# A decoder's first stage: decays moved from VectorE to GpSimd, later gate sums, earlier filter loads, filter tiles swapped

## The chip, the cores and the metric

The kernel runs on one core of a Trainium2 chip. The metric is the device time of one execution in microseconds (us). The engines are PE (TensorE), with its weight loads listed as PEld, DVE (VectorE), ACT (ScalarE), POOL (GpSimd) and SP (SyncE, which here only issues transfers). Each engine runs its own instructions in order and waits for others by semaphores. POOL also issues some transfers. All transfers are carried by the core's 16 DMA engines.

## The reference

The whole program is one decoder layer on 32 sequences of 128 positions and width 256: a delta-rule attention with filtered value paths, a cross attention, and a mixture of experts, each behind a layer norm. The change touches the first part alone, which prepares the attention:

```python
q = silu(dwconv(hs @ Wq, conv_q))        # 4 taps; k and v likewise
beta = sigmoid(hs @ Wb)
q, k = l2norm(q), l2norm(k)              # x * rsqrt(sum(x*x) + 1e-6), per head
kb = k * beta[..., None]
attn = where(strict, -(kb @ k^T), 0)     # per chunk of 32 positions
T = inv(eye(32) - attn)
paths = [dwconv(v, fir_s), dwconv(v, fir_m), dwconv(v, fir_l), delta, v]   # 3, 15 and 64 taps
gate_in = concat([hs, stats(paths)], -1)
logits = gelu(gate_in @ gW1 + gb1) @ gW2 + gb2
```

The "decays" of the kernel are beta/|k| (`beta_r`) and beta/|k|^2 (`decay`, `neg_decay`): 16 numbers for each of 128 positions and each block of four sequences. The "gate rows" are the rows of gW1 that belong to the statistics; rows that multiply the same number are added up once.

## The kernel before

The function `project_and_filter` is the first of the program's stages. Semaphores are cleared and all engines meet at its end, before `mix_paths` begins. It has two parts.

**The blocks.** The 4096 positions are taken in eight blocks of 512 (`NBLK`), n = 0 to 7. In a turn of the loop PE projects v, q and k (`projections(2)`, `(0)`, `(1)`, L523), ACT scales the first tap out of PSUM (L645), DVE adds three more taps (`convolutions`, L780) and ACT applies silu (L663). The projections have two pairs of PSUM banks, so a projection waits for the convolution two before it. POOL squares q and k (`square`, L905); PE sums the squares per head in `small_rows` (L541) and turns them (L548); DVE keeps them (`keep_squares`, L794); POOL takes the power -1/2 (`inverse_norms`, L912); then five instructions on 128x16 tiles make the decays (`decays`, L806 to L816, on DVE). PE also makes the products of k with itself (`grams`, L585), which DVE scales by the decays (`scale_grams`, L829). The result `ndG` is stored twice by SP: its diagonal 32x32 blocks (`store_blocks`, L413) and the whole (`store_grams`, L418).

SP loads the x tile of block n (`load_x`, L397) as soon as `small_rows` of block n-2 is done, then stores q and k of block n-2 and the two stores of block n-4. PE wants that tile in the projection after next. POOL meanwhile fetches the gate rows in eight transfers of 1280 KB, each added onto the same tile (`gate_rows`, L919); each waits for the one before to land. When all are in, POOL adds up the tile in three sums (`sum_gate_rows`, L924) and one scaling (L956), which makes `gate_step` 5. That tile shares its memory with `nd`, into which the stored diagonal blocks are loaded back in three pieces (`load_blocks`, L425), the first only after `gate_step` 5.

**The filters.** The three filters are done by PE in 16 chunks of 16 channels (`filters`, L598). Chunk n wants its matrices (`load_toep`, L338, two transfers) and its window of values (`load_window`, L432, four transfers). Both have two buffers, so the loads for chunk n wait for chunk n-2. Results lie in two halves of PSUM (chunk 0 and the odd chunks in one, the other even ones in the other) and have to be kept in 12 pieces by ACT (L733) or DVE (L843) before the half is used again. In the chunks of `SHARED_CHUNKS` (0, 1 and 10 to 15) an even chunk gives four pieces to DVE and eight to ACT, an odd chunk eight to DVE and four to ACT; in the others ACT keeps all. Between chunks 1 and 10 DVE inverts the 32x32 blocks by rows (L888, L892), when all three `load_blocks` have landed. In DVE's order the inversion stands between the pieces of chunk 1 and those of the next shared chunk.

At the end SP stores the inverses (L487) and loads what the next stage needs first: the Gram tile and the k and q tiles (L497, L499) into the memory of one filter matrix tile, and the inverses again (L505, eight transfers) into two stretches, one of which is the memory of the other filter matrix tile and is blanked by POOL (L975) first.

What sets the order is the order of the code on each engine; there is no planner.

## Time and profile before

| what | value |
|---|---|
| time, median of 3 runs | 1453.32 us (1452.68 to 1458.87) |
| the profiled execution's own time | 1457.75 us |
| its span, first to last instruction | 1456.0 us |
| first stage, up to the meeting of the engines | 296.65 us |
| busy in that stage: PE, DVE, ACT, POOL | 214.59, 240.43, 157.77, 104.68 us |
| DMA share in that stage, and after it | 0.76, 0.27 |
| granted TensorE clock in that stage, and after it | 0.89, 0.97 |

Times in the rows are counted from the span's start. A row of the timeline merges instructions of one line that follow each other; the bracket at its end is the idle time of the engine before it and what ended it. "DMA share" is the mean busy share of the 16 DMA engines (it can read a little over 1). The page's chain of waits ends in the last stage and does not reach back to this one, so this stage is read from timelines.

### The profile page before, as it was taken

To read this page: it belongs to the slowest core of one execution; us is meant where nothing else is said; L and a number is where in the kernel's file an instruction comes from. 1 tells how busy PE (TensorE), PEld (TensorE's weight loads), DVE (VectorE), ACT (ScalarE), POOL (GpSimd) and SP (SyncE) were. 2 spreads that over 40 slices of the span, in tenths; PEclk is the share of its full clock that TensorE was granted. 3 is DMA by queue.
4 is the path that set the end of the run, shared out by engine and by line. 5 is a ranking of instruction groups with operands and counts; after the bars stand their busy time and mean duration, and the time that the engine had idled before them with its cause. 6 is when DMAs were issued, how large, how long until landed. Compare 5 with 4: busy or idle time off the path is not lost. (4 is left out here: it accounts for less than half of the span.)

```text
span 1456.0 us, 24868 instructions
## 1 busy us (share of the span) xinstructions
PE 1285.7 (88%) x8361; PEld 974.0 (67%) x8361; DVE 926.4 (64%) x1725; ACT 637.2 (44%) x1208; POOL 529.2 (36%) x462
## 2 busy tenths in 40 slices
PE   7889556789999999759999999979989999999895
PEld 2434356678888888638777887754667777777553
DVE  7899778569999999636666566656622222222396
ACT  4444249857777777613343333322023233233223
POOL 4556500015555554513223322211334444444211
PEclk9999878889999999869999999989999999999998
DMA  5898685743333333212232222123021111111354
GB/s 115 224 230 243 161 243 165 237 113 102 102 87 87 86 101 94 88 37 77 77 106 92 70 64 66 62 88 119 0 69 62 64 62 63 62 62 66 108 169 135
DMA packets 147260, 155.04 MB, mean 106 GB/s; under 512 B 63424, under 2 KB 112160, under 8 KB 145632
## 3 DMA queue, kind: packets, MB, share of 16 engines
q1 hardware_dynamic: 132704, 120.16, 28.0%
q0 software_dynamic: 8224, 29.11, 7.8%
q10 hardware_dynamic: 6240, 4.53, 1.0%
q8 instruction: 61, 1.00, 0.3%
q14 instruction: 31, 0.25, 0.1%
HBM read 101.44 MB, written 42.86 MB: 99 GB/s over the span
## 5 line engine op out<-in xcount | busy, mean ns | idle before, releaser
L2684 DVE TENSOR_TENSOR hidden<-unit_psum,gate 128x352 f32<-128x352 f32 x71 | 37.2, 524 | 202.1 <-ACT gate L2647 202.1
L2065 POOL TENSOR_TENSOR scores<-scores,score_max 128x1024 f32<-128x1024 f32 x32 | 60.7, 1898 | 194.3 <-DVE score_max L1994 194.3
L523 PE MATMUL proj_psum<-filtered 128*128 128x512 f32 x192 | 96.4, 650 | 24.4 <-DMA filtered<-in_xT 15.0
L1919 ACT ACTIVATE scoresT<-mix_attend_psum 128x512 f32<-128x512 f32 x64 | 38.0, 597 | 178.4 <-PE mix_attend_psum L1813 178.4
L2461 POOL DMA_INDIRECT arena<-x_rows,token_of_slot x71 | 69.0, 972 | 120.1 <-PE unit_psum L2573 103.1
L598 PE MATMUL proj_psum<-window,arena 128*128 128x128 f32 x512 | 74.6, 312 | 39.5 <-issue 19.8
L2598 PE MATMUL unit_psum<-wd,hiddenT 128*128 (+1 forms) x426 | 104.0, 380 | 0.7 <-ACT hiddenT L2655 0.7
L780 DVE SCALAR_TENSOR_TENSOR filtered<-proj_psum,conv_taps,filtered 128x508 f32<-128x508 f32 (+1 forms) x144 | 95.0, 733 | 14.1 <-ACT filtered L645 14.1
L733 ACT ACTIVATE filtered<-proj_psum 32x512 f32<-32x512 f32 x144 | 84.6, 587 | 36.0 <-PE proj_psum L598 32.6
L598 PEld LDWEIGHTS proj_psum<-window,arena 128*128 128x128 f32 x512 | 72.0, 224 | 42.1 <-issue 26.8
L2579 PE MATMUL unit_psum<-wg,rowsT 128*128 x284 | 96.4, 462 | 0.7 <-ACT rowsT L2641 0.7
L2579 PE MATMUL unit_psum<-wu,rowsT 128*128 x284 | 96.8, 464 | 0.0
L2541 POOL DMA_INDIRECT outs<-unit_out,choice_of_slot x71 | 70.3, 990 | 68.7 <-DVE unit_out L2689 66.4
L2647 ACT ACTIVATE gate<-unit_psum 128x352 f32<-128x352 f32 x71 | 32.9, 464 | 129.8 <-PE unit_psum L2579 129.8
L523 PEld LDWEIGHTS proj_psum<-filtered 128*128 128x128 f32 x192 | 37.9, 208 | 67.8 <-issue 51.7
L2598 PEld LDWEIGHTS unit_psum<-wd,hiddenT 128*128 128x128 f32 (+1 forms) x426 | 75.6, 191 | 8.5 <-issue 1.0
L2579 PEld LDWEIGHTS unit_psum<-wu,rowsT 128*128 128x128 f32 x284 | 54.5, 192 | 30.6 <-issue 1.0
L1191 PEld LDWEIGHTS mix_attend_psum<-beta_r_v_to_solution,arena 128*32 128x32 f32 x1024 | 59.5, 111 | 21.9 <-issue 16.0
L1191 PE MATMUL mix_attend_psum<-beta_r_v_to_solution,arena 128*32 128x64 f32 x1024 | 69.8, 222 | 1.4 <-ACT beta_r_v_to_solution L1314 1.4
L1229 PE MATMUL mix_attend_psum<-xT_tiles,gate_w_x 128*128 128x256 f32 x256 | 66.3, 392 | 0.0
L2653 ACT ACTIVATE hiddenT<-unit_psum 128x256 f32<-128x256 f32 x71 | 27.3, 384 | 81.2 <-PE unit_psum L2588 81.2
L912 POOL TENSOR_TENSOR qk_ssq<-qk_ssq,minus_half 128x32 f32<-128x32 f32 x8 | 43.5, 5437 | 52.6 <-DVE qk_ssq L794 52.6
(285 smaller groups left out, 3104.9 us busy)
## 6 DMA issues: line engine op xcount, KB each, us to landing
neg_decay_blocks<-in_gw1s POOLq DMA_DIRECT2D x8, 1280.0 KB, 10.5
arena<-in_fir SPq DMA_DIRECT2D x32, 288.0 KB, 3.6
ndg<-filtered SPq DMA_DIRECT2D x8, 1024.0 KB, 5.8
arena<-ndg SPq DMA_DIRECT2D x16, 512.0 KB, 3.9
arena<-in_ctxT SPq DMA_DIRECT2D x16, 512.0 KB, 3.9
arena<-outs SPq DMA_DIRECT2D x32, 256.0 KB, 2.8
window<-value SPq DMA_DIRECT2D x32, 192.0 KB, 3.4
filtered<-in_xT SPq DMA_DIRECT2D x8, 512.0 KB, 5.5
```

The lines of the kernel that those rows point to most:

```text
L523: mm = pe.matmul(psum[:, pair_bank(n, p, m % 2), :], wqkv[m // KD][:, k, (m % KD) * 128:(m % KD) * 128 + 128], xT[:, u, k, :], start=(k == ...
L598: mm = pe.matmul(fir_psum[:, half_of(n), TC * w + c, :], toep[toep_of(n)][:, w, TAPW * c:TAPW * c + 128], window[:, u, :, (TC * w + c) // ...
L733: act.activation(out, kept, ACT.Copy).then_inc(kept_act[half_of(n)], 1)
L780: ins = dve.scalar_tensor_tensor(out=acc[:, :, s:L], in0=raw[:, :, 0:L - s], scalar=taps[:, c // KD, c % KD, TAPS - 1 - s:TAPS - s], in1=a ...
L912: pool.tensor_tensor(ssq[:, u, :, :], ssq[:, u, :, :], wide(wide(M.minus_half[:, 0], [128, 2 * H], 1), [128, BB, 2 * H], 1), ALU.pow).then ...
L1191: mm = pe.matmul(psum[rows, SOLVE, at:at + DV], solver[:, u, t, h, rows], xs[:, u, at:at + DV], start=True, stop=True)
L1229: mm = pe.matmul(psum[:, GATE + m // 2, at:at + P * L], gw1x[:, k, m * 128:m * 128 + 128], xT[:, k, :], start=(m % 2 == 0 and k == 0), sto ...
L2065: pool.tensor_tensor(sc[:, i % 2, t, :, :], sc[:, i % 2, t, :, :], wide(mx[:, t, :], [128, XH, L], 2), ALU.subtract).then_inc(shifted[t], 1)
L2461: return pool.indirect_dma_start(out=unit_rows(M)[:, n % 2, :], out_offset=None, in_=M.x2_dram[:, :], in_offset=bass.IndirectOffsetOnAxis( ...
L2541: pool.indirect_dma_start(out=M.outs_dram[:, :], out_offset=bass.IndirectOffsetOnAxis(ap=M.choice_of[:, n:n + 1], axis=0), in_=done[:, u, ...
L2579: mm = pe.matmul(psum[:, u, bank, 0:EH], rowsT[:, u, k, :], w[:, bass.ds(expert, 1), k, :].rearrange("p e n -> p (e n)"), start=(k == 0), ...
L2598: mm = pe.matmul(psum[:, u, DOWN, 0:D], hidT[0:HR[t], u, t, :], M.wd[0:HR[t], bass.ds(expert, 1), t, :].rearrange("p e n -> p (e n)"), sta ...
```

## The change

Five edits, all in the first stage:

- `decays(n)` goes from DVE to POOL, right behind `inverse_norms(n)` and ahead of the squares of the next block.
- The second and third sum of the gate rows and the scaling go from the start of POOL's turn n = 7 to its end, behind the last squares.
- SP's order behind the loop: the stores of block 5's diagonal blocks and of the last q and k go ahead of the wait for `gate_step` 5; the matrices and the window of chunk 2 go ahead of block 7's store, window 3 ahead of the last `load_blocks`, and the whole Gram stores of blocks 6 and 7 between later filter loads.
- `SHARED_CHUNKS` begins at 9 instead of 10.
- `toep_of(n)` is n % 2 instead of (n + 1) % 2. So chunk 15 reads the tile in which the Gram, k and q tiles of the next stage are to lie, and chunk 14 the one that is blanked. SP's loads at the end and POOL's blanking change places accordingly.

```diff
-        SHARED_CHUNKS = {0, 1, *range(10, NFC)}
+        SHARED_CHUNKS = {0, 1, *range(9, NFC)}
         def toep_of(n):
-            return (n + 1) % 2
+            return n % 2
...
             store_grams(last - 3)
+            store_blocks(last - 2)
+            store_qk(last)
+            store_grams(last - 2)
             sp.wait_ge(gate_step, 5)
             load_blocks(0, last - 2)
-            store_blocks(last - 2)
-            store_grams(last - 2)
             for g in range(2):
                 sp.wait_ge(v_kept[g], NBLK)
             load_window(0)
             load_window(1)
             store_blocks(last - 1)
+            load_toep(sp, 2)
+            load_window(2)
+            store_blocks(last)
             load_blocks(last - 2, last)
-            store_blocks(last)
-            load_toep(sp, 2)
+            load_window(3)
             load_blocks(last, NBLK)
-            load_window(2)
-            store_qk(last)
+            load_toep(sp, 3)
             store_grams(last - 1)
+            load_toep(sp, 4)
+            load_window(4)
             store_grams(last)
-            load_toep(sp, 3)
-            load_window(3)
-            for n in range(4, NFC):
+            for n in range(5, NFC):
...
-            for w in range(2):
-                sp.wait_ge(half_done[w], NFC - 1)
-            n = 2 * L
-            sp.dma_start(arena(M, 1024, 2, H * L), M.ndg_dram[0:2]...).then_inc(mix_in, 16)
-            for at, src in ((2048, M.kT_dram), (2560, M.qT_dram)): ...
             sp.wait_ge(inv_stored, 16)
             for at, blanks in ((0, 1), (3072, 2)):
                 sp.wait_ge(mix_blank, blanks)
...
+            for w in range(2):
+                sp.wait_ge(half_done[w], NFC)
+            n = 2 * L
+            sp.dma_start(arena(M, 1024, 2, H * L), M.ndg_dram[0:2]...).then_inc(mix_in, 16)
+            for at, src in ((2048, M.kT_dram), (2560, M.qT_dram)): ...
...
         @block.vector
-            def decays(n): ...
-                if n >= 2:
-                    decays(n - 2)
-            decays(last - 1)
-            decays(last)
         @block.gpsimd
+            def decays(n):
+                pool.wait_ge(tanh_done, n + 1)
+                pool.wait_ge(norms_done, n + 1)
+                if n >= 2:
+                    for g in range(2):
+                        pool.wait_ge(gram_scaled[g], n - 1)
+                ...  five instructions, each waiting for the one it reads
             for n in range(NBLK):
-                if n == 7: sum_gate_rows(2, 2); sum_gate_rows(1, 3); ... tensor_scalar(M.gw1s ...)
                 if n >= 1:
                     inverse_norms(n - 1)
+                    decays(n - 1)
                 if n == 2:
                     gate_rows(3)
                 square(0)(n)
                 square(1)(n)
                 if n <= 5:
                     gate_rows((1, 2, 4, 5, 6, 7)[n])
                 if n == 6:
                     pool.wait_ge(gate_in, 16 * NBLK)
                     sum_gate_rows(4, 1)
+                if n == 7: sum_gate_rows(2, 2); sum_gate_rows(1, 3); ... tensor_scalar(M.gw1s ...)
             inverse_norms(NBLK - 1)
+            decays(NBLK - 1)
...
-                pool.wait_ge(half_done[w], NFC)
+                pool.wait_ge(half_done[w], NFC - 1)
             pool.memset(arena(M, 3072, 1024), 0.0).then_inc(mix_blank, 1)
```

Three places show the order on an engine. On POOL, at turns 6 and 7, before (the tile `neg_decay_blocks` holds the gate rows there; `filtered` the squares; `qk_ssq` the norms):

```order
L912 TENSOR_TENSOR qk_ssq<-qk_ssq,minus_half 128x32
L905 TENSOR_TENSOR filtered<-filtered 128x1024 x2
L924 TENSOR_TENSOR neg_decay_blocks<-neg_decay_blocks 80x2048
L924 TENSOR_TENSOR neg_decay_blocks<-neg_decay_blocks 80x1024
L924 TENSOR_TENSOR neg_decay_blocks<-neg_decay_blocks 80x512
L956 TENSOR_SCALAR gw1s<-neg_decay_blocks,stat_scale 80x512
L912 TENSOR_TENSOR qk_ssq<-qk_ssq,minus_half 128x32
L905 TENSOR_TENSOR filtered<-filtered 128x1024 x2
L912 TENSOR_TENSOR qk_ssq<-qk_ssq,minus_half 128x32
```

and in the changed kernel, from the first sum on:

```order
L922 TENSOR_TENSOR neg_decay_blocks<-neg_decay_blocks 80x2048
L889 TENSOR_TENSOR qk_ssq<-qk_ssq,minus_half 128x32
L901 TENSOR_SCALAR tanh_beta<-tanh_beta 128x16
L903 COPY rq<-qk_ssq 128x16
L905 TENSOR_TENSOR beta_r<-tanh_beta,qk_ssq 128x16
L908 TENSOR_TENSOR decay<-beta_r,qk_ssq 128x16
L911 TENSOR_SCALAR neg_decay<-decay 128x16
L882 TENSOR_TENSOR filtered<-filtered 128x1024 x2
L922 TENSOR_TENSOR neg_decay_blocks<-neg_decay_blocks 80x1024
L922 TENSOR_TENSOR neg_decay_blocks<-neg_decay_blocks 80x512
L966 TENSOR_SCALAR gw1s<-neg_decay_blocks,stat_scale 80x512
L889 TENSOR_TENSOR qk_ssq<-qk_ssq,minus_half 128x32
```

The power of block 6, its decays and the last squares now stand ahead of the last two sums and the scaling, and these ahead of the power of block 7.

On SP, behind the loop over the blocks, from the first `load_blocks` (80x4096) to the first window, before:

```order
L425 DMA neg_decay_blocks<-nd 80x4096
L413 DMA nd<-filtered 32x16x32 x4
L418 DMA ndg<-filtered 128x4x512
L432 DMA window<-value 32x512
L432 DMA window<-value 64x512
L432 DMA window<-value 96x512 x2
```

and in the changed kernel:

```order
L413 DMA nd<-filtered 32x16x32 x4
L404 DMA qT<-filtered 128x2x512
L404 DMA kT<-filtered 128x2x512
L418 DMA ndg<-filtered 128x4x512
L425 DMA neg_decay_blocks<-nd 80x4096
L432 DMA window<-value 32x512
L432 DMA window<-value 64x512
L432 DMA window<-value 96x512 x2
```

The first `load_blocks`, with its wait for `gate_step` 5, has moved from two stores ahead of the window to directly ahead of it.

On SP at the end of the stage, before:

```order
L487 DMA inv<-inverses 128x4096
L497 DMA arena<-ndg 128x2x512
L499 DMA arena<-kT 128x2x256
L499 DMA arena<-qT 128x2x256
L505 DMA arena<-inv 32x8x32 x8
```

and in the changed kernel:

```order
L489 DMA inv<-inverses 128x4096
L500 DMA arena<-inv 32x8x32 x8
L506 DMA arena<-ndg 128x2x512
L508 DMA arena<-kT 128x2x256
L508 DMA arena<-qT 128x2x256
```

The three tile loads have moved behind the eight loads of the inverses, which wait for the store of the inverses to land.

## Rows read from the trace of the kernel before

**Rows 1.** Stretch of the blocks: busy us by engine, PEclk, DMA share, GB/s.
```profile
64.00:140.00 76.00, 67.41 (x323) 33.14 (x322) 70.88 (x114) 34.66 (x53) 41.87 (x17) 0.96 0.92 229
```

**Rows 2.** Waits of PE, 60 to 146: waiter, awaited, total, times, longest.
```profile
PE proj_psum L523 <- DMA filtered<-in_xT: 4.4, 2, 3.8
PE proj_psum L585 <- DVE filtered L829: 3.2, 3, 1.1
```

**Rows 3.** Transfers issued between 84.0 and 86.3: size, us from issue to landing.
```profile
neg_decay_blocks<-in_gw1s POOLq DMA_DIRECT2D x1, 1280.0 KB, 13.3
filtered<-in_xT SPq DMA_DIRECT2D x1, 512.0 KB, 12.0
```

**Rows 4.** Timeline of PE: start, us, instruction, idle before.
```profile
134.23 3.70 PE L523 MATMUL proj_psum<-filtered 128*128 128x512 f32 x8 [0.64 <-DMA filtered<-in_xT]
...
151.35 6.71 PE L523 MATMUL proj_psum<-filtered 128*128 128x512 f32 x8 [6.13 <-DVE filtered L780]
...
175.29 3.87 PE L598 MATMUL proj_psum<-window,arena 128*128 128x128 f32 x32 [1.00 <-issue]
184.50 5.59 PE L598 MATMUL proj_psum<-window,arena 128*128 128x128 f32 x32 [5.34 <-ACT filtered L733]
```

**Rows 5.** Timeline of DVE.
```profile
137.29 1.22 DVE L806 TENSOR_SCALAR tanh_beta<-tanh_beta 128x16 f32<-128x16 f32 x1
...
145.11 2.21 DVE L816 TENSOR_SCALAR neg_decay<-decay 128x16 f32<-128x16 f32 x1
...
196.47 0.35 DVE L888 TENSOR_TENSOR arena<-inverses,neg_decay_blocks 128x62 f32<-128x62 f32 x2
...
264.04 2.85 DVE L843 COPY filtered<-proj_psum 32x512 f32<-32x512 f32 x4 [13.43 <-PE proj_psum L598]
...
288.57 5.71 DVE L843 COPY filtered<-proj_psum 32x512 f32<-32x512 f32 x8 [1.35 <-PE proj_psum L598]
```

**Rows 6.** Timeline of POOL, blocks 6 and 7.
```profile
136.59 3.74 POOL L905 TENSOR_TENSOR filtered<-filtered 128x1024 f32<-128x1024 f32 x2
140.30 8.33 POOL L924 TENSOR_TENSOR neg_decay_blocks<-neg_decay_blocks 80x2048 f32<-80x2048 f32 x3
...
155.29 5.44 POOL L912 TENSOR_TENSOR qk_ssq<-qk_ssq,minus_half 128x32 f32<-128x32 f32 x1 [4.99 <-DVE qk_ssq L794]
```

**Rows 7.** Groups of POOL by form, whole span: count, busy us, mean ns, idle.
```profile
L2073 POOL TENSOR_TENSOR ln_inverse_std<-ln_mean_var,minus_half 128x2 f32<-128x2 f32 x16 | 11.5, 717 | 44.0 <-DVE ln_mean_var L2033 44.0
...
L1540 POOL TENSOR_TENSOR beta_r_v_to_solution<-value,beta_r 128x256 f32<-128x256 f32 x12 | 7.1, 614 | 9.8 <-PE mix_attend_psum L1203 9.8
...
L924 POOL TENSOR_TENSOR neg_decay_blocks<-neg_decay_blocks 80x1024 f32<-80x1024 f32 x1 | 2.4, 2375 | 0.1
L956 POOL TENSOR_SCALAR gw1s<-neg_decay_blocks,stat_scale 80x512 f32<-80x512 f32 x1 | 1.6, 1574 | 0.1
L924 POOL TENSOR_TENSOR neg_decay_blocks<-neg_decay_blocks 80x512 f32<-80x512 f32 x1 | 1.3, 1267 | 0.1
...
L2426 POOL IOTA rank<- 128x8 f32 x1 | 0.1, 140 | 0.0
```

**Rows 8.** Timeline of SP: start, us that the issues took.
```profile
167.89 6.04 SPq L432 DMA_DIRECT2D window<-value  x8
...
281.47 0.53 SPq L487 DMA_DIRECT2D inv<-inverses  x1
...
289.58 3.97 SPq L505 DMA_DIRECT2D arena<-inv  x8
```

**Rows 9.** First `load_blocks`, issued at 150.33: size, us to landing.
```profile
neg_decay_blocks<-nd SPq DMA_DIRECT2D x1, 1280.0 KB, 8.0
```

**Rows 10.** Third `load_blocks`, issued at 185.78: size, us to landing.
```profile
neg_decay_blocks<-nd SPq DMA_DIRECT2D x1, 256.0 KB, 5.0
```

**Rows 11.** Timeline of ACT: the filter pieces of chunks 3 to 11.
```profile
213.01 58.76 ACT L733 ACTIVATE filtered<-proj_psum 32x512 f32<-32x512 f32 x96 [9.07 <-PE proj_psum L598]
```

**Rows 12.** Timeline of all engines: first PE instruction of the next stage.
```profile
296.69 0.61 PE L1171 MATMUL mix_attend_psum<-arena 128*96 128x96 f32 x2 [8.22 <-PEq L132]
```

50 lines of the change are left out of this document (22 added, 28 removed).

## The prediction

> **What bounds the kernel now.** The chain of waits on the page ends in the last stage and says nothing of this one, so I read the first 297 us by sums over a stretch, then PE's waits, then the transfers that end them, then the timelines. The stage falls into three parts with different limits.
>
> In the blocks no engine alone is the limit. From 64 to 140 us PE is busy 67.4 of 76, DVE 70.9, and the DMA engines 0.92 of the time [rows 1]. PE's idle time there is ended by the transfer of an x tile (4.4 us) and by DVE's scaling of the Grams (3.2 us) [rows 2]. The longest x wait has a plain cause: a gate transfer issued just after 84.0 took 13.3 us to land and the x tile issued two microseconds behind it 12.0 [rows 3], so both landed within a microsecond of each other, near 98. The x tile waited for the gate rows.
>
> In the last turn DVE is the limit. The decays of block 5, five instructions on 16 columns, lasted from 137.29 to 147.32 [rows 5], while POOL did its sums from 140.30 on [rows 6]; PE then waited 6.13 us for a convolution and its projection took 6.71 us where the one at 134.23 had taken 3.70 [rows 4].
>
> In the filters ACT keeps pieces without a pause from 213.01 for 58.76 us, 96 pieces of 0.61 [rows 11], while DVE inverts from 196.47 to 250.61 (264.04 less its 13.43 idle) [rows 5] without a gap. After it SP closes the stage with one serial chain: store of the inverses at 281.47, its landing and eight loads from 289.58 [rows 8], next stage at 296.69 [rows 12].
>
> **The decays on POOL.** The trace shows no plain POOL instruction of 16 columns. Below, an iota on eight columns takes 0.14 us; above, a power on two columns 0.72 [rows 7]: five cost 0.7 to 3.6 us. Between 256 columns at 0.61 [rows 7] and 1024 at 1.87 (half of 3.74) [rows 6] a column costs 1.64 ns, so 16 columns come to 0.22; five of them and four waits of 0.1 like those before the sums [rows 7] make 1.5. I take 1.5; the row of 256 columns is the same kind of instruction.
>
> That POOL took 10 us of DVE's time for this argues for the move. The Trainium skill, GPSIMD Engine Reference, section 4.1 (Engine selection), speaks against it: elementwise work belongs on VectorE, POOL being about twice as slow with two inputs. By that rule the five would cost about twice an undisturbed DVE's, some 1.7 us, which is an estimate from that page and would add 0.2 a turn.
>
> **Part 1, up to the projection at 134.23: no change.** DVE loses its decays, so the 3.2 us for which PE waited on the scaling go. But the time so won runs into transfers that are busy 0.92 of this stretch: the same gate rows, x tiles and stores have to pass, and only 0.08 of 76 us, 6.1, is idle. On the other side the decays stand ahead of the squares, and the third gate transfer, and the squares stand ahead of most of the others, so POOL issues each 1.5 us later or more, while x is issued when PE's sum of squares is done, which does not move as far. An x tile that now gets away before a gate transfer would be caught behind it. Best: 128 (134.2 less 6.1). Worst: 138 (3.6 later). I take 134.2, as the x wait that sets it is set by the transfers today.
>
> **Part 2, from there to chunk 0: 0.8 us less.** The convolution that began at 147.3 behind the decays can begin at 138.6 (projection 134.23 + 3.70, and 0.7 for ACT, an estimate), so the power of block 6 starts 8.7 earlier than 155.29 [rows 6], at 146.6, and PE's last projection loses its 6.13 wait and 3.0 of slow running [rows 4]. All this is then handed to POOL in order: power 5.44 to 152.0, decays 1.5 to 153.5, squares 3.74 to 157.3 [rows 6], and now the two sums and the scaling, 2.38 + 1.27 + 1.57 and three gaps of 0.1 [rows 7], to 162.8. That is `gate_step` 5, which came at 150.3 before (140.30 + 8.33 + 1.57 and a gap [rows 6, 7]). SP waits for it ahead of window 0; before, window 0 went out at 167.89 [rows 8] when the values were there. Now it goes out at 163.2, but directly behind the 1280 KB of the first `load_blocks`, which takes 8.0 us to land [rows 9]. Chunk 0 began 7.4 us after the first window issue (175.29 less 167.89). With nothing in the way it would begin at 170.6; with all of the 7.4 behind the landing at 170.8, at 178.2. I take 172.8: the issues overlap with the load and only the transfers queue. That is 2.5 earlier, but PE has stood idle for some 8 us, and chunk 1, after 5.34 idle, took 5.59 where chunk 0 took 3.87 [rows 4]: 1.7 back. Chunk 0 ends 0.8 earlier; bounds 4.7 earlier to 4.6 later. The last decays (1.5 against DVE's free five) end before chunk 0 does and cost nothing; without that cover 1.5.
>
> **Part 3, the filters: 4.1 us less at chunk 15.** Window 2 and window 3 no longer wait behind the late stores. ACT's 9.07 us pause before 213.01 [rows 11] mostly closes, and eight pieces of chunk 9, 4.9 us, leave it. Taken alone these are worth 14 us. But chunk 9's pieces on DVE stand behind the inversion, and DVE's slack before its next shared chunk was 13.43 [rows 5]: chunk 9 comes 7.35 (12 pieces) before chunk 10 and everything is 9 earlier, so DVE is late. The inversion itself starts 1.4 later: the third `load_blocks` now stands behind window 3, which waits for chunk 1 (184.50 + 5.59 = 190.1 [rows 4]); four issues 3.0 (half of 6.04 [rows 8]) and 5.0 to land [rows 10] make 198.1 where it began at 196.47, of which I take 1.4 as the issues may be quicker. From the inversion's end the chain alternates: eight pieces of chunk 9, 5.71 [rows 5]; chunk 11 on PE after a pause, 5.59; its pieces 5.71; chunk 13, 3.87 [rows 4], its pieces 5.71; chunk 15, 3.87; and about 1 us twice for loads. Together 32.5, against 38.0 (288.57 less 250.61) [rows 5]. So 5.5 less, 1.4 more.
>
> **Part 4, the end: 4.0 us more.** Before, the three tile loads went out while the store of the inverses was landing, 289.58 less 281.47 = 8.1 [rows 8]. Now they stand behind that landing, the eight loads (3.97 [rows 8]) and chunk 15. They cost three issues, about 1.3, and a landing of 5.0 as another load of 256 KB [rows 10], in place of the 2 or so that the eight loads needed to land; chunk 15, and with it the store, is some 0.6 apart more than before. The row of 12.0 [rows 3] is an upper bound for a landing in traffic; 1.3 alone the lower end. The blanking leaves the path: under 1 us, covered by the landing.
>
> **The sum.** 0 - 0.8 - 4.1 + 4.0 = 0.9 us less: 1457.75 goes to 1456.9. The profiled execution was 4.4 above the median of 1453.32, so I forecast 1452.4.
>
> **Rivals.**
>
> The transfers make way. For it: PE waited only 4.4 us for x in the stretch [rows 2], and if x is issued a little before the gate transfer it may pass. Against: 0.92 busy [rows 1]. It gives 6.1 in part 1, and with window 0 unhindered up to 3.9 in part 2: 1452.4 less 6 to 10, say 1444.5. Chance 0.25.
>
> POOL becomes the limit (slower). If five small instructions cost near 3.6, power, decays and squares take 12.8 a block, and PE's sums, ACT's copy and DVE's keep come on top before the next power; the gate transfers, and the x tile behind the last of them, come 3.6 later, `gate_step` 5 another 2.1, and PE idles into slow running once more, 3.0. 1452.4 + 8.7 = 1461. It decides from about 2.5 us per turn. Against it: the rows of 256 columns. Chance 0.13.
>
> Every gate transfer goes ahead of x, even where x was issued first but lies behind a Gram store of 1 MB on SP's queue. Then the last x lands a microsecond behind the last gate transfer, which is 1.5 later than before, and the short wait of 0.64 [rows 4] grows: part 1 costs 2 us. 1454.4, chance 0.20.
> The Trainium skill, DMA: Bandwidth & Descriptors, section Queues, rings and completion order, has the rule for this: a DMA engine takes turns between queues, a packet at a time. The pair of 13.3 and 12.0 [rows 3] agrees with it, but also with plain order of arrival.
>
> **How the numbers follow.** My forecast has 0.42, and its own range is 1447 to 1457 (parts 2 to 4 each off by 2 to 3). A measurement of this kernel can tell about 0.5%, 7.3 us, from no change: faster means under 1446.1, slower over 1460.6. The first rival and the lower tail of the forecast make 0.27 faster, the second and an upper tail 0.14 slower, the rest 0.59. The range reaches to the first rival and nearly to the second, 1444 to 1460.
>
> **What would show it.** Right: the five POOL instructions take about 1.5 us in all; DVE's stall at 137 is gone and PE's last projection takes 3.7; SP's first `load_blocks` goes out near 163 with window 0 behind it and PE idles some 8 us before chunk 0; DVE's copies begin at the end of the inversion with no idle; the three tile loads are the last to land. Wrong: the projection of block 7 well before 131 or after 137; window 0 landing at the old distance from its issue; DVE idle before chunk 9; a next stage that begins within 9 us of chunk 15.

## The result and the profile after

The changed kernel is slower. Its median is 1463.9 us (1458.26 to 1467.59, 13 runs), that of the kernel before, in 13 runs beside it, 1456.09 (1452.13 to 1461.96). The ratio is 1.0048, 95% interval 1.0034 to 1.0062, so 7.0 us are lost (0.0048 of 1456), just inside the half per cent that the prediction called telling. The forecast was 1452.4 in a range of 1444 to 1460: wrong. (2.8 of the 11.5 us between forecast and median are the kernel before itself, whose three first runs had 1453.32.) The profiled execution took 1463.18 (span 1461.5); the first stage ended 4.6 us later than in that of before.

The blocks first, by the same stretch as [rows 1] (busy us by engine, granted clock, DMA share, GB/s):

```profile
64.00:140.00 76.00, 65.74 (x320) 32.93 (x319) 56.92 (x92) 33.13 (x52) 43.82 (x36) 0.93 0.92 228
```

DVE's work fell from 70.9 to 56.9 us and POOL's rose by 2, but the DMA share is 0.92 again and PE does no more in it than before. Next the timeline of PE, for [rows 4, 12] (start, us, instruction, count, idle before it and what ended that):

```profile
91.99 3.70 PE L525 MATMUL proj_psum<-filtered 128*128 128x512 f32 x8
...
115.94 2.08 PE L587 MATMUL proj_psum<-filtered 64*128 64x128 f32 x16 [9.06 <-DVE filtered L810]
...
135.74 3.70 PE L525 MATMUL proj_psum<-filtered 128*128 128x512 f32 x8
...
146.57 3.62 PE L525 MATMUL proj_psum<-filtered 128*128 128x512 f32 x8
...
178.17 6.05 PE L600 MATMUL proj_psum<-window,arena 128*128 128x128 f32 x32 [10.45 <-issue]
...
203.53 5.36 PE L600 MATMUL proj_psum<-window,arena 128*128 128x128 f32 x32 [4.83 <-DMA arena<-in_fir]
...
286.50 3.87 PE L600 MATMUL proj_psum<-window,arena 128*128 128x128 f32 x32 [2.38 <-DVE filtered L824]
301.26 2.84 PE L1171 MATMUL mix_attend_psum<-arena 128*96 128x96 f32 x16 [10.90 <-PEq L132]
```

Four things are to be seen. The long wait for x of [rows 3] is gone (the projection runs at 91.99 where it ran at 98.01), but the 6 us are lost again at 115.94. The stall of 6.13 us in the last projection is gone (146.57, 3.62 us). Chunk 0 nevertheless begins 2.9 us later than before, behind 10.45 us of idle time, and takes 6.05 us instead of 3.87. And the next stage begins 10.90 us behind chunk 15 instead of 8.2.

The timelines of DVE and of POOL show the wait behind 115.94, the start of the inversion, DVE's pieces behind it, and the moved instructions:

```profile
114.50 1.29 DVE L810 TENSOR_TENSOR filtered<-proj_psum,neg_decay 128x512 f32<-128x512 f32 x2 [10.07 <-DMA ndg<-filtered]
...
202.36 0.36 DVE L865 TENSOR_TENSOR arena<-inverses,neg_decay_blocks 128x62 f32<-128x62 f32 x2 [0.83 <-DMA neg_decay_blocks<-nd]
...
257.46 8.58 DVE L824 COPY filtered<-proj_psum 32x512 f32<-32x512 f32 x12 [0.95 <-issue]
```

```profile
137.79 0.19 POOL L901 TENSOR_SCALAR tanh_beta<-tanh_beta 128x16 f32<-128x16 f32 x1 [0.16 <-POOL qk_ssq L889]
137.94 0.19 POOL L903 COPY rq<-qk_ssq 128x16 f32<-128x16 f32 x1
138.11 0.21 POOL L905 TENSOR_TENSOR beta_r<-tanh_beta,qk_ssq 128x16 f32<-128x16 f32 x1
138.40 0.22 POOL L908 TENSOR_TENSOR decay<-beta_r,qk_ssq 128x16 f32<-128x16 f32 x1
138.70 0.26 POOL L911 TENSOR_SCALAR neg_decay<-decay 128x16 f32<-128x16 f32 x1
...
162.84 1.56 POOL L966 TENSOR_SCALAR gw1s<-neg_decay_blocks,stat_scale 80x512 f32<-80x512 f32 x1
164.51 5.45 POOL L889 TENSOR_TENSOR qk_ssq<-qk_ssq,minus_half 128x32 f32<-128x32 f32 x1
```

SP's timeline, for [rows 8], and the transfers issued from 160 to 170 us, for [rows 9] (size each, median us from issue to landing):

```profile
164.43 0.35 SPq L425 DMA_DIRECT2D neg_decay_blocks<-nd  x1
164.88 6.06 SPq L432 DMA_DIRECT2D window<-value  x8
...
195.10 2.45 SPq L432 DMA_DIRECT2D window<-value  x4
197.65 0.53 SPq L425 DMA_DIRECT2D neg_decay_blocks<-nd  x1
...
283.36 0.53 SPq L489 DMA_DIRECT2D inv<-inverses  x1
290.64 3.78 SPq L500 DMA_DIRECT2D arena<-inv  x8
294.54 0.39 SPq L506 DMA_DIRECT2D arena<-ndg  x1
```

```profile
neg_decay_blocks<-nd SPq DMA_DIRECT2D x1, 1280.0 KB, 10.4
...
window<-value SPq DMA_DIRECT2D x3, 192.0 KB, 9.7
wo<-in_wo ACTq DMA_DIRECT2D x1, 256.0 KB, 12.3
```

The windows went out 3.0 us earlier than before (164.88 for 167.89), but the first `load_blocks` lay ahead of them and ACT's weights beside them, and the eight took 8.9 to 10.7 us each to land where they had taken 3.8 to 4.9 in the kernel before. The profile names no releaser for PE's 10.45 us, but the fourth window transfer was issued near 168 and landed near 178, when chunk 0 began. Where that load had been before, and where it is now, is told by the DMA share (the last number but one) of the stretches around it, first in the kernel before, then in the changed one:

```profile
146.00:158.00 12.00, 6.65 (x9) 2.78 (x10) 10.40 (x16) 0.00 (x0) 6.83 (x4) 0.57 0.69 195
158.00:164.00 6.00, 2.24 (x25) 1.65 (x23) 5.18 (x10) 4.80 (x7) 4.65 (x3) 1.00 0.00 0
```

```profile
151.00:156.00 5.00, 1.38 (x18) 0.95 (x14) 5.00 (x8) 3.90 (x6) 4.68 (x7) 0.95 0.00 0
...
164.00:178.00 14.00, 3.13 (x48) 2.77 (x48) 3.96 (x7) 0.18 (x1) 6.85 (x7) 0.68 0.95 219
```

Before, it was carried between 150 and 158, and after it the DMA engines had nothing to do until 164. Now they are empty from 151 to 156 and full from 164 on.

### The profile page after: what moved, and what is told of

Read it like the earlier page. It is cut to its first block and busy times, and to the rows that moved or that the text cites. A ratio compares the mean times of both kernels' runs of the same rounds, so it can differ in the third digit from the quotient of the medians.

```text
span 1461.5 us, 24869 instructions
## 1 busy us (share of the span) xinstructions
PE 1287.1 (88%) x8361; PEld 977.1 (67%) x8361; DVE 903.4 (62%) x1693; ACT 632.5 (43%) x1200; POOL 537.1 (37%) x502
## 5 line engine op out<-in xcount | busy, mean ns | idle before, releaser
L600 PE MATMUL proj_psum<-window,arena 128*128 128x128 f32 x512 | 77.9, 322 | 44.7 <-issue 20.7
L600 PEld LDWEIGHTS proj_psum<-window,arena 128*128 128x128 f32 x512 | 75.9, 235 | 46.8 <-issue 36.0
L525 PE MATMUL proj_psum<-filtered 128*128 128x512 f32 x192 | 91.5, 622 | 14.2 <-DMA filtered<-in_xT 12.3
L735 ACT ACTIVATE filtered<-proj_psum 32x512 f32<-32x512 f32 x136 | 79.9, 587 | 48.8 <-PE proj_psum L600 45.7
L1419 DVE TENSOR_REDUCE path_stats<-filtered 128x12 f32 (+1 forms) x64 | 60.3, 942 | 5.1 <-PEq L132 5.1
## 6 DMA issues: line engine op xcount, KB each, us to landing
neg_decay_blocks<-in_gw1s POOLq DMA_DIRECT2D x8, 1280.0 KB, 10.7
```

The costliest lines, as they stand in the source:

```text
L525: mm = pe.matmul(psum[:, pair_bank(n, p, m % 2), :], wqkv[m // KD][:, k, (m % KD) * 128:(m % KD) * 128 + 128], xT[:, u, k, :], start=(k == ...
L600: mm = pe.matmul(fir_psum[:, half_of(n), TC * w + c, :], toep[toep_of(n)][:, w, TAPW * c:TAPW * c + 128], window[:, u, :, (TC * w + c) // ...
L735: act.activation(out, kept, ACT.Copy).then_inc(kept_act[half_of(n)], 1)
L1419: dve.tensor_reduce(stat[:, u, t, 0:12, s], fir, AX.XY, ALU.add, apply_absolute_value=mag)
```

## The experiments

Ratios are to the kernel before as it ran beside each of them, with their 95% intervals. From each profile these times were read (us): the start of the projection of v of block 7, the start of chunk 0 and how long it took, the start of the inversion, the end of chunk 15 (its start and its duration added up), and the first PE instruction of the next stage.

| kernel | block 7 | chunk 0 | inversion | chunk 15 ends | next stage | ratio |
|---|---|---|---|---|---|---|
| before | 134.23 | 175.29, 3.87 | 196.47 | 288.47 | 296.69 | 1 |
| changed | 135.74 | 178.17, 6.05 | 202.36 | 290.37 | 301.26 | 1.0048 (1.0034 to 1.0062) |
| e1 | 132.95 | 170.82, 5.82 | 194.96 | 282.97 | 295.36 | 1.0023 (1.0011 to 1.0035) |
| e2 | 137.59 | 181.56, 6.77 | 207.43 | 299.00 | 306.12 | 1.0038 (1.0023 to 1.0054) |
| e3 | 133.03 | 173.60, 5.52 | 197.18 | 288.50 | 299.15 | 1.0060 (1.0035 to 1.0085) |
| e4 | 133.93 | 178.92, 5.43 | 202.52 | 289.30 | 301.47 | 1.0070 (1.0047 to 1.0093) |
| f1 | 136.26 | 172.93, 5.47 | 196.69 | 283.10 | 292.17 | 0.9970 (0.9946 to 0.9994) |
| f2 | 135.53 | 170.84, 5.47 | 194.64 | 286.25 | 293.37 | 1.0000 (0.9979 to 1.0021) |
| f3 | 133.53 | 165.17, 3.88 | 196.53 | 283.46 | 290.58 | 0.9988 (0.9964 to 1.0012) |
| f4 | 119.50 | 161.86, 5.20 | 186.36 | 275.65 | 287.89 | 0.9953 (0.9934 to 0.9972) |
| g1 | 135.10 | 168.63, 3.89 | 196.95 | 288.45 | 295.87 | 1.0005 (0.9984 to 1.0026) |
| g2 | 133.79 | 167.10, 3.89 | 194.50 | 286.36 | 293.48 | 0.9996 (0.9981 to 1.0012) |
| g3 | 132.08 | 166.73, 3.89 | 187.65 | 278.94 | 287.30 | 0.9986 (0.9969 to 1.0002) |
| g4 | 126.66 | 164.62, 3.90 | 186.74 | 276.64 | 285.13 | 0.9961 (0.9946 to 0.9977) |
| h1 | 134.29 | 168.07, 3.90 | 199.33 | 285.53 | 292.66 | 0.9981 (0.9968 to 0.9994) |
| h2 | 132.44 | 166.07, 3.90 | 187.06 | 285.37 | 292.49 | 1.0020 (1.0004 to 1.0036) |
| h3 | 132.81 | 170.43, 3.89 | 191.57 | 278.18 | 290.01 | 0.9998 (0.9984 to 1.0011) |
| i1 | 135.01 | 172.22, 3.89 | 193.30 | 281.96 | 289.07 | 0.9959 (0.9941 to 0.9977) |
| i2 | 133.93 | 171.18, 5.54 | 193.69 | 282.55 | 290.64 | 0.9988 (0.9972 to 1.0003) |
| j1 | 131.72 | 165.75, 3.90 | 187.92 | 279.50 | 289.56 | 1.0004 (0.9983 to 1.0024) |

### One part undone at a time (e1 to e4)

e1, the windows ahead of the load:

```diff
-            sp.wait_ge(gate_step, 5)
-            load_blocks(0, last - 2)
             for g in range(2):
                 sp.wait_ge(v_kept[g], NBLK)
             load_window(0)
             load_window(1)
+            sp.wait_ge(gate_step, 5)
+            load_blocks(0, last - 2)
```

> The changed kernel with the wait for the values and windows 0 and 1 ahead of the wait for gate_step 5 and of the first load_blocks; nothing else. Queue theory (the loss is made before chunk 0, because the windows go out 4.5 us after SP is free and then share the DMA engines with 1280 KB of load_blocks and ACT's weight loads): the windows go out near 160.4, land near 167, chunk 0 begins when PE is free, at 168 in place of 178.17, and at full clock; the inversion starts 8 us or more before 202.36; the ratio to the kernel before is 0.998 (0.995 to 1.001) in place of 1.0048. Tail theory (the loss is made behind chunk 15): chunk 0 comes early, but load_blocks is then what the windows were, the third one and the inversion stay near 200, ratio 1.003 to 1.005. POOL theory (the decays on POOL cost the time): 1.003 to 1.005.

Half of it came: chunk 0 began at 170.82, still slow, and the ratio fell to 1.0023, outside the 0.995 to 1.001 of the queue theory. The 1280 KB behind the windows now took 10.4 us in front of chunk 2's matrices, for which PE then waited 5.2 us.

e2, the tile pairs and the end of the stage as before:

```diff
-            return n % 2
+            return (n + 1) % 2
...
+            for w in range(2):
+                sp.wait_ge(half_done[w], NFC - 1)
+            ... (the three tile loads)
             sp.wait_ge(inv_stored, 16)
             ... (the eight loads)
-            for w in range(2):
-                sp.wait_ge(half_done[w], NFC)
-            ... (the three tile loads)
...
-                pool.wait_ge(half_done[w], NFC - 1)
+                pool.wait_ge(half_done[w], NFC)
```

> The changed kernel with the tile pairs, SP's order at the end of the stage and POOL's blanking as before. Queue theory: from the end of chunk 15 to the next stage 8.2 us again in place of 10.9, chunk 0 unchanged near 178; ratio 1.003 (1.0015 to 1.004). Tail theory: the whole loss goes, ratio 1.000 or less. POOL theory: 1.004 to 1.005.

From chunk 15 to the next stage 7.1 us instead of 10.9, but in that profile the filters took 4.5 us longer, and the ratio moved by 0.0010 only. Alone this would say that the end costs little; f1 and i1 say otherwise.

e3, the sums of turn 7 at its start again:

```diff
             for n in range(NBLK):
+                if n == 7:
+                    sum_gate_rows(2, 2)
+                    sum_gate_rows(1, 3)
+                    ... (the scaling; the same lines go at the end of the turn)
                 if n >= 1:
                     inverse_norms(n - 1)
```

> The changed kernel with the second and third gate sum and the scaling at the start of POOL's turn 7 again, ahead of the power of block 6. gate_step 5 then comes near 152.5, the power of block 6 near 152.6 (4.0 later), so SP never waits for it: load_blocks goes out near 160.4 and the windows right behind it. Queue theory: window 0 still queues behind 1280 KB, lands near 170, chunk 0 begins near 171 (7 earlier): ratio 1.000 (0.998 to 1.002). If only the wait for gate_step matters and not the company of load_blocks, chunk 0 begins at 168. Tail theory and POOL theory: 1.004 to 1.006, as the later power of block 6 costs PE its 4 us again.

Missed. `load_blocks` did go out 6.7 us earlier (157.74) and chunk 0 4.6 earlier, but the ratio is 1.006: late sums are not what costs, as long as SP still sends the load among the windows.

e4, the decays back on DVE in the places of before:

```diff
                 if n >= 3:
                     scale_grams(1)(n - 3)
+                if n >= 2:
+                    decays(n - 2)
...
                     inverse_norms(n - 1)
-                    decays(n - 1)
```

> The changed kernel with the decays back on VectorE, in the places of the kernel before; sums late, SP's order, shared chunks and tail as changed. POOL theory: the decays on POOL are what costs, ratio 1.000 or less. Queue theory: gate_step 5 still comes last and windows stay behind load_blocks, chunk 0 begins within 2 us of 178; ratio 1.003 to 1.007. With no sums running beside them the five instructions should take under 2 us on VectorE, also in the last turn.

The POOL theory falls: 1.0070, above the changed kernel if anything. The second half of the expectation missed: in the last turn the five instructions took 8 us (135.37 to 143.32) with no sum of turn 7 beside them. The timelines of DVE and, in the second fence, POOL show why:

```profile
135.37 1.21 DVE L808 TENSOR_SCALAR tanh_beta<-tanh_beta 128x16 f32<-128x16 f32 x1
136.50 1.94 DVE L810 COPY rq<-qk_ssq 128x16 f32<-128x16 f32 x1
138.35 4.55 DVE L812 TENSOR_TENSOR beta_r<-tanh_beta,qk_ssq 128x16 f32<-128x16 f32 x1
142.94 0.17 DVE L815 TENSOR_TENSOR decay<-beta_r,qk_ssq 128x16 f32<-128x16 f32 x1
```

```profile
134.67 3.74 POOL L907 TENSOR_TENSOR filtered<-filtered 128x1024 f32<-128x1024 f32 x2
138.37 4.50 POOL L926 TENSOR_TENSOR neg_decay_blocks<-neg_decay_blocks 80x2048 f32<-80x2048 f32 x1
```

Each of the first three ends within 0.1 us of the large POOL instruction that it met: the two squares (3.74 us together, so the first near 136.5 and the second at 138.4) and the first sum, which belongs to turn 6 (142.87). The fourth met none and took 0.17 us.

### What the blocks wait for (f4, g4)

Both leave out seven of the eight gate transfers, f4 in the changed kernel, g4 in the one before:

```diff
-                if n == 2:
-                    gate_rows(3)
...
-                if n <= 5:
-                    gate_rows((1, 2, 4, 5, 6, 7)[n])
...
-                    pool.wait_ge(gate_in, 16 * NBLK)
+                    pool.wait_ge(gate_in, 16)
```

> The changed kernel, with seven of the eight gate transfers left out (7 times 1280 KB; the gate rows of the other parts are not added, so the gate weights are incomplete). Transfer theory (the blocks run at the pace of the transfers, and where PE waits moves with who is first in a race): PE's waits for x and DVE's for a Gram store vanish, the projection of v of block 7 begins at 128 or earlier in place of 135.7, the ratio falls by 0.004 or more from 1.0048, to 1.001 or less. DVE or POOL theory (an engine sets the turn): that projection begins within 2 us of 134 and the ratio stays over 1.003.

> The kernel before, with seven of the eight gate transfers left out, as f4 did it with the changed kernel (the gate weights are incomplete). In f4 the turn fell to a steady 16.1 us and the projection of v of block 7 came at 119.5. Transfer theory: the same here, 119.5 to 123, with a turn of 16.1 to 16.6, and a ratio of 0.990 (0.988 to 0.992). VectorE theory (its decays set the turn of the kernel before as well): turns of 17 us or more, that projection at 126 or later, ratio 0.994 or more. Beside f4 it also tells what the decays are worth where transfers don't hide it.

The transfer theory holds for the changed kernel, by more than expected: block 7's projection comes 16 us earlier and PE hardly idles. Of g4 the VectorE theory got the place right (126.66, turns of 17.5 us): there DVE is the limit. The stretch from 64 to 120 us, f4 above, g4 below, columns as in [rows 1]:

```profile
64.00:120.00 56.00, 55.54 (x295) 28.49 (x290) 49.74 (x81) 28.54 (x46) 33.80 (x25) 1.00 0.61 187
```

```profile
64.00:120.00 56.00, 51.92 (x273) 25.73 (x272) 55.79 (x90) 27.75 (x42) 27.39 (x9) 1.00 0.51 156
```

So the decays on POOL are worth 7 us in the blocks where seven of the eight gate transfers are left out (126.66 less 119.50), and the transfers hide all of it that can be told: in the 16 profiles with them whose decays are on POOL that projection begins between 131.7 and 137.6, at 134.1 in the mean, where the two with the decays on DVE, before and e4, had 134.23 and 133.93. Which wait eats the time differs from one execution to the next. Up to there the code is the same but for the tile that takes the first filter matrices, yet f2's PE waited 8.9 us for x and none for the Gram scaling, f1's 9.5 us for the scaling, which waited for a Gram store, and none for x.

### The end of the stage, and earlier windows (f1, f2, f3, g1, g2)

f1 is e1 with the old end of e2. f2 is e1 with the store of the inverses moved up:

```diff
             for n in range(5, NFC):
+                if n == 13:
+                    for g in range(2):
+                        sp.wait_ge(inv_row[g], CB - 1)
+                    sp.dma_start(M.inv_dram..., inv[:, :, :, :]).then_inc(inv_stored, 16)
                 load_toep(sp, n)
                 load_window(n)
```

> The kernel of e1_windows_first (windows 0 and 1 first) with the tile pairs and the end of the stage as before. In the four profiles with the swapped pairs the next stage began 10.9, 12.4, 10.6 and 12.2 us behind the end of chunk 15, in the two with the old ones 8.2 and 7.1. Tail-as-a-term theory: those 4 us come back one for one, ratio to the kernel before 0.9995 (0.998 to 1.001) in place of 1.0023. Rival (the filters give it back: with the old pairs the chunks took 110.7 and 109.3 us from the end of chunk 0 to that of chunk 15, with the swapped ones 105 to 109.4): the gain is 1 us or less, ratio 1.0015 to 1.003.

> The kernel of e1_windows_first with the store of the inverses ahead of the loads for chunk 13 instead of behind those for chunk 15; tile pairs swapped. The inversion ended at 249.2 there and its store went out at 275.75, because SP's loads for chunks 13 to 15 stood ahead. Chain theory (the landing of the store and the eight loads hold up the three tile loads): the store is out and landed before chunk 15, the eight loads go out while chunks 14 and 15 run, the tile loads 0.5 us behind chunk 15; from its end to the next stage 7.3 us in place of 12.4, ratio 0.9990 (0.997 to 1.001). Rival (the three tile loads need 8 us or more by themselves): 10 us or more, ratio 1.0015 or more.

f1 gained 0.0053 over e1, more than the term, and lies below the 0.998 to 1.001 expected. f2 closed the gap to 7.1 us as expected, but gained 0.0023 instead of 0.0033; PE waited 6.65 us for a window ahead of chunk 13, behind the store, of which more at h2.

f3 is f2 with two stores behind the windows, g1 is f3 with two more moves, g2 is g1 with chunk 9 given back:

```diff
-            store_qk(last)
-            store_grams(last - 2)
             for g in range(2):
                 sp.wait_ge(v_kept[g], NBLK)
             load_window(0)
             load_window(1)
+            store_qk(last)
+            store_grams(last - 2)
```

```diff
+            keep_pieces(0)
             scale_grams(1)(last)
             scale_grams(0)(last)
-            keep_pieces(0)
...
-            load_window(3)
             load_blocks(last, NBLK)
+            load_window(3)
```

```diff
-        SHARED_CHUNKS = {0, 1, *range(9, NFC)}
+        SHARED_CHUNKS = {0, 1, *range(10, NFC)}
```

> The kernel of f2_windows_inv_early with windows 0 and 1 also ahead of the last stores of q and k and of the Gram store of block 5 (1.5 MB, 2.2 us of issues and the transfers behind which window 0 took 5.6 us to land each). Queue theory: windows go out at about 159, as soon as the values are there, and land near 165; chunk 0 begins when PE is free at 167 in place of 170.8, at full clock, and ends 5 us earlier than in f2; total 3 to 5 less than f2, ratio 0.996 (0.994 to 0.999). Rival (window 0 is not the limit any more): same as f2 within 1 us.

> The kernel of f3_windows_ahead_inv_early with VectorE's pieces of chunk 0 ahead of its last two Gram scalings, and the third load_blocks ahead of window 3. In f3 chunk 0 was early (165.17, full clock) but VectorE came to its pieces only at 176.25, as the last scaling waited 9.82 us for the Gram store that had been put behind the windows, so chunk 1 began at 179.35; the inversion began at 196.53 after 5.09 us of waiting for the third load_blocks. Cover theory: chunk 1 begins near 174.5, five earlier, the inversion three or more earlier, and the stage ends 3 to 5 us earlier than in f3: ratio to the kernel before 0.996 (0.994 to 0.998). Rival (ScalarE's twelve pieces a chunk and the inversion set the pace from chunk 2 on and give it back): within 1 us of f3, 0.998 to 1.000.

> The kernel of g1_pieces_first with the shared chunks from 10 on again, as before. In all runs with chunk 9 shared VectorE went from the inversion to 12 pieces without a pause, PE waited 3.6 to 5.8 us for it ahead of chunk 11, and the chunks behind ran in slow pairs. Late-VectorE theory: giving chunk 9 back to ScalarE costs it 4.9 us of pieces but lets VectorE catch up: same as g1 within 2 us, ratio 0.995 to 0.998. Rival (sharing chunk 9 is the gain of the filters): 3 us or more slower than g1, 0.998 or more.

In f3 chunk 0 came when PE was free, at 165.17 and at full clock (granted clock 1.00, where chunk 0 of the changed kernel had 0.62), and still little was gained. Its timelines of PE and DVE:

```profile
179.35 5.62 PE L601 MATMUL proj_psum<-window,arena 128*128 128x128 f32 x32 [10.30 <-DVE filtered L825]
```

```profile
173.74 2.48 DVE L811 TENSOR_TENSOR filtered<-proj_psum,neg_decay 128x512 f32<-128x512 f32 x4 [9.82 <-DMA ndg<-filtered]
```

The Gram store that was put behind the windows is waited for by DVE's last scaling, and chunk 0's pieces stand behind that scaling. g1 took this wait away (chunk 1 at 177.86) and gained nothing that can be told (1.0005, where 0.994 to 0.998 was expected), nor did g2 differ from it, so that sharing chunk 9 gained nothing on this order: in g1 PE waits for transfers ahead of chunks 3, 13 and 15 (4.9, 3.8 and 2.4 us).

### Each part alone, upward from before (g3, h1, h2, i1, h3), and the last cause (i2, j1)

g3 is the kernel before with nothing but the decays on POOL (e4's diff the other way round). h1 is g3 with

```diff
-            load_blocks(last, NBLK)
             load_window(2)
             store_qk(last)
             ...
             load_window(3)
+            load_blocks(last, NBLK)
```

i1 is g3 with `SHARED_CHUNKS` from 9 (g2's diff the other way round) and nothing else, h2 is i1 with f2's diff, h3 is i1 with the swapped pairs (e2's diff the other way round).

> The kernel before with one edit: the decays on POOL, right behind the power and ahead of the squares. Transfer theory: nothing is gained up to the projection of v of block 7 (132 to 137, the scatter of the race for the transfers), and behind it the stall of 6.1 us in the last projection goes, the power of block 6 starts when the sums end (near 150.5 instead of 155.3), windows go out 4 earlier with nothing ahead of them: ratio 0.997 (0.995 to 0.999). POOL theory (the decays cost on POOL what they save on VectorE): 1.000 to 1.003.

> The kernel of g3_before_pool_decays with one line moved: the third load_blocks behind window 3, as in the changed kernel, instead of ahead of window 2. It is then issued near 191 instead of 176.5 and the inversion begins near 199 instead of 187.65; chunks 0 to 2 are untouched. Inversion theory (chunk 15 ends a fixed 86 to 92 us behind the start of the inversion): chunk 15 ends 6 to 11 us later than in g3 and the ratio to the kernel before is 1.004 (1.002 to 1.007). Rival (ScalarE's pieces set the pace from chunk 3 on; VectorE had 9.79 us of idle ahead of its first shared chunk): the 11 us are mostly taken by that idle time, ratio within 0.002 of g3's 0.9986.

> The kernel of g3_before_pool_decays with chunk 9 shared as in the changed kernel, and the store of the inverses ahead of the loads for chunk 13; tile pairs and the end of the stage as before. With the inversion started near 188 VectorE is free at 241.5, when chunk 9 ends (242.5 in g3), so its eight pieces leave ScalarE's line of 92 pieces without making VectorE late: chunk 15 ends 4 us earlier, and the next stage begins 7.2 instead of 8.4 us behind it. Slack theory: ratio 0.9955 (0.993 to 0.998). Rival (the shared chunks are bound by VectorE's twelve pieces and PE's slow pairs in any case): same as g3, 0.998 to 1.000.

> The kernel of h2_shared9_inv_early without its early store of the inverses: the kernel before with the decays on POOL and chunk 9 shared, nothing else. In h2 the store took 8.92 us to land right ahead of chunk 13's loads, whose window then took up to 8.1 us, and PE waited 7.12 us for it. Store theory: this wait goes, chunk 15 ends near 280 in place of 285.4; from there 8.3 us to the next stage; ratio to the kernel before 0.9965 (0.994 to 0.999). Rival (sharing chunk 9 is what costs, through slow pairs): 1.001 or more, as h2.

> The changed kernel with SP's order behind the loop and the place of the gate sums as before: decays on POOL, chunk 9 shared, tile pairs swapped with their end of the stage. Against h2 only the end differs (tile loads last, store of the inverses behind all filter loads). Tail-as-a-term theory: from the end of chunk 15 to the next stage 11 to 12 us where h2 has 7.2, and a ratio 0.003 above h2's, 0.9985 (0.996 to 1.001). Order theory: with the load order undone the loss of the changed kernel is gone, so this ratio is 0.004 or more under 1.0048 in any case. Rival (the loss of the changed kernel is mostly its tail): 1.003 or more.

The decays alone give -0.0014, with an interval that takes in no change; the transfer theory's place was right, its size of 0.003 was at the edge of the interval. h1 fells the theory that the start of the inversion sets the end: it began 11.7 us later, and the medians of 12 runs each are 1452.82 and 1452.54. The 6.6 us between the two profiles at chunk 15 are no measure, since g3's profiled execution, with a span of 1446.4, was its quickest. DVE's idle time took the delay: it idled 9.79 us ahead of its first shared chunk in g3 and 0.95 in h1. h2 missed, and i1 tells why. The store of 2 MB landed ahead of chunk 13's loads; h2's transfers from 255.3 to 258 us and PE's wait from 255 to 276 (total, times, longest):

```profile
inv<-inverses SPq DMA_DIRECT2D x1, 2048.0 KB, 8.9
arena<-in_fir SPq DMA_DIRECT2D x2, 288.0 KB, 10.0
```

```profile
PE proj_psum L599 <- DMA window<-value: 9.4, 2, 7.1
```

Without it i1 is at 0.9959, the fastest of the kernels that leave nothing out, 1450.94 us in the median, and its interval lies under those of both kernels. h3 differs from i1 in the swapped pairs alone and is 0.0039 above it. The first PE instruction of the next stage, i1 above, h3 below:

```profile
289.07 2.84 PE L1169 MATMUL mix_attend_psum<-arena 128*96 128x96 f32 x16 [7.12 <-PEq L132]
```

```profile
290.01 2.85 PE L1169 MATMUL mix_attend_psum<-arena 128*96 128x96 f32 x16 [11.84 <-PEq L132]
```

h3 is the changed kernel with SP's order and the place of the sums undone. What is left between them is 0.0050. i2 is f1 with the second half of g1's diff. j1 is e3 with the first load where it was before, all else of the changed order kept:

```diff
+            sp.wait_ge(gate_step, 5)
+            load_blocks(0, last - 2)
             store_blocks(last - 2)
             store_qk(last)
             store_grams(last - 2)
-            sp.wait_ge(gate_step, 5)
-            load_blocks(0, last - 2)
             for g in range(2):
                 sp.wait_ge(v_kept[g], NBLK)
             load_window(0)
```

> The kernel of f1_windows_old_tail with the third load_blocks ahead of window 3 instead of behind it. f1 had 0.997 (0.9946 to 0.9994); its inversion began at 196.69 and VectorE copied without a pause behind it, while PE waited 3.85 us for that. Theory: the load goes out up to 2.5 us earlier (four window issues), the inversion begins 1 to 3 us earlier and the stage ends as much earlier: 0.9955 (0.993 to 0.998). Rival (the load waits for VectorE's last Gram scaling and for its store in any case): 0.997.

> The kernel of e3_sums_early with the wait for gate_step 5 and the first load_blocks ahead of the three stores that the changed load order had put before it, so at the end of SP's loop as in the kernel before; all else of the changed load order stays. Traffic theory (1280 KB among the windows are what the changed order costs): load_blocks goes out near 150 as in h3 and lands near 158, windows land near 165 to 167 behind the stores of q, k and Grams, chunk 0 begins near 168 to 170 in place of 173.6 of e3, ratio to the kernel before 0.9995 (0.997 to 1.002). Rival (the other moved loads and stores cost the rest): chunk 0 early, but the ratio stays at 1.0025 or more.

i2 did no better than f1 (0.9988 where 0.9955 was expected), though its inversion began 3.0 us earlier. j1 answers the question: the same instructions as e3, one transfer earlier, and the ratio goes from 1.0060 to 1.0004. The 0.0056 between them is uncertain by 0.0032. From 146.7 to 155 us the DMA share is 0.06 in e3 and 0.86 in j1, where the load is carried then. In e3 the load took 13.0 us to land and the window transfers 9.0 to 10.8; in j1 they took 8.0 and 3.8 to 5.4, though the windows still stand behind the stores of q, k and block 5's Grams. From h3 j1 differs in the other moved loads and stores alone, and the two ratios (0.9998 and 1.0004) agree: those moves cost nothing that can be told. j1's rows (SP, then PE, then the load's size and landing):

```profile
146.70 0.31 SPq L425 DMA_DIRECT2D neg_decay_blocks<-nd  x1
```

```profile
165.75 3.90 PE L600 MATMUL proj_psum<-window,arena 128*128 128x128 f32 x32
```

```profile
neg_decay_blocks<-nd SPq DMA_DIRECT2D x1, 1280.0 KB, 8.0
```

## Why the prediction was wrong

Going up from before by one part at a time, with a thousandth of the ratio as 1.455 us: the decays on POOL -2.0 us (g3), chunk 9 shared -3.9 (i1 less g3), the swapped pairs +5.7 (h3 less i1), SP's order with the late sums +7.3 (changed less h3). That they add up to the 7.0 measured is no test, since each is the difference to the kernel before it in the row. Each is uncertain by 2.4 to 3.6 us (the half widths of the two intervals, added as squares), so the -2.0 is not clear of noise, and another order of steps could share them out otherwise: chunk 9 gained nothing between g2 and g1.

- **The decays: right.** 1.3 us a turn with their waits (137.79 to 138.96, and 0.16 behind the power), where 1.5 was taken. The other estimate, 1.7 us by the rule of the Trainium skill (GPSIMD Engine Reference, section 4.1), doubled all five, though the page says this of two inputs and only two of the five have two; here these two took 0.21 and 0.22 us, 1.3 times the 0.17 that each took on DVE with POOL idle (at 176.80 and 177.01 in the kernel before).
- **Part 1: right.** No change in the mean that can be told, for the reason given, though a single execution scatters by some 3 us either way. The rival by which the transfers make way fell: x did get ahead of the gate transfer in the profile after, and the time was lost to a Gram store instead. The rival by which every gate transfer goes ahead of x fell with it: of the two issued within half a microsecond near 84.5, x landed in 7.3 us and the gate transfer in 15.1, though x stood behind a Gram store of 1 MB on SP's queue.
- **Part 2: the step that failed.** All instants up to the windows' issue came as worked out, counted from block 7's projection: the power of block 6 at +12.9 (12.4 was forecast), `gate_step` 5 at +28.7 (28.6), the first window at +29.1 (29.0). Then I let the transfers of window 0 queue only in part behind `load_blocks` and took 172.8 for chunk 0, between 170.6 and 178.2. It came at 178.17, of which 1.5 is what part 1 had scattered, so near the worst end: the load itself took 10.4 us instead of 8.0 (the Gram store of block 5, issued at 159.56 and 6.2 us in landing, was still passing; the change puts it ahead of this load too, which the list of edits does not name), and the windows landed 9 to 11 us behind their issue. PE had idled 10.45 us by then, and chunk 0 took 6.05 us at a mean granted clock of 0.62, where it had taken 3.87 at 1.00 before. It took 5.2 to 6.8 us in all nine profiles in which PE had idled ahead of it for 3.7 to 11.3 us, and 3.87 to 3.90 in the other eleven. In the profiles chunk 0 ended 5.1 us later instead of 0.8 earlier. The row that should have warned is the DMA share: I worked out when the load would be issued, but not that the stretch it left had empty DMA engines and the one it entered was full (in the kernel before 0.00 from 158 to 164 and 1.01 from 168.00 to 175.30). None of the four signs of being wrong came, so they could not point here: the windows landed later than I took, not at the old distance. j1 shows this as the cause: with that one load back in the empty stretch the loss of the order is gone.
- **Part 3: near in the profile, its size not settled.** From the end of chunk 0 to that of chunk 15 3.2 us less in the profiles where 4.1 was forecast, and -3.9 for chunk 9 alone in the runs of g3 and i1. But in i1 DVE was done with chunk 9 early enough to wait for chunk 10 (1.38 us); in g1, where it was late and PE waited 3.92 us for it, the same edit gained nothing over g2. So the 3.9 is not shown for the changed kernel, in which DVE was late as said (twelve pieces without a pause behind the inversion, and PE waited 3.78 us for it ahead of chunk 11). The inversion began 4.5 us later than I had it, by the later chunk 0; h1 shows that such a delay alone need not cost. That it costs nothing in the changed kernel either, where DVE has no slack left, was not tested; i2 comes nearest, whose inversion began 3.0 us ahead of f1's and whose chunk 15 ended 0.6 earlier.
- **Part 4: right in kind, its size not settled.** 2.7 us more in the profile (1.8 to 4.2 in the seven profiles with this end, against 8.2), where 4.0 was forecast. In the three pairs of runs that differ in the swapped pairs and their end alone it is 5.7 us (i1 and h3), 7.7 (f1 and e1) and 1.5 (e2 and changed), each uncertain by 3 to 4. Why the old end gave so little in e2 stays open.
- **POOL as the limit: fell.** That the measured loss is near this rival's 8.7 us is luck, as the mechanism is another: e4 is no faster.

Taken as rows, the sum 0 - 0.8 - 4.1 + 4.0 becomes 0 + 5.3 - 3.9 + 5.7 = 7.1, with part 2 as the decays and the order together (-2.0 + 7.3). So part 2 was mis-sized by some 6 us, and parts 3 and 4 by less than these runs can tell.

## What to carry to other kernels

Where transfers share a busy stretch, the issue time of a load says little; read the DMA share of the stretch that a moved load leaves and of the one it enters, and price it by what lies ahead of it in its queue. A load that nobody waits for yet was better sent ahead of the crowd than into it (j1 against e3), and moving a store out of one reader's way can hit another two steps on (in f3 DVE's last scaling waited for the Gram store, in h2 the loads of chunk 13 for the store of the inverses). Adding parts one at a time from the kernel before (g3, i1, h3) made clearer what undoing them one at a time from the changed kernel had left unclear, because parts that gained and parts that lost were mixed there; what a part is worth can still depend on the others, as chunk 9 shows.

## What the runs showed of the hardware

A DVE instruction of 16 columns that reads and writes SBUF was held up until the large POOL square or sum that it met had ended: 4.55 us against 0.17, ending with POOL's 4.50 (e4). The convolutions, which read PSUM too, were not: twelve took 7.89 us in the changed kernel (from 140.54, POOL in its squares and that sum for most of it) and 7.88 in e4 (from 143.24, POOL idle). The Trainium skill, SBUF — State Buffer, section SBUF: two separate sides, states this as an exclusive lock on a port pair that VectorE and GpSimd share, held for a whole instruction, not a division of bandwidth; the rows of e4 agree. So the five instructions were cheaper on POOL (0.19 to 0.26 us each) than on DVE beside POOL's squares and sums, where two of them took 1.3 and 1.6 us in the mean of six blocks in the kernel before.
